# A node stage in a graph network: x shifted three turns ahead, q multiplied ahead of k and v

### What does this kernel compute?

```python
x = x + gat_conv(h, src, dst, W2, a_src2, a_dst2, b2)   # out / (s + EPS) + b2, added to x
h = jnp.maximum(_layernorm(x), 0.0)
q = (h @ Wq + bq).reshape(n, H, HD)                     # H = 8 heads, HD = 16
k = (h @ Wk + bk).reshape(n, H, HD)
v = (h @ Wv + bv).reshape(n, H, HD)
# the next stage gathers k and v by edge source and q by edge destination
```

### What was edited?

GpSimd shifts the x of three turns before the loop instead of two, and then stays three ahead. TensorE multiplies q before k and v, and SyncE stores q before k and v. VectorE adds the biases of k and v after the statistics of the turn ahead, and before its factors, instead of after the factors. ScalarE's copy of h_T waits for the product that now reads its buffer last (k and v).

```diff
@@ SyncE, in the loop over k @@
                         if there(k - 1):
+                            sp.wait_ge(q_ready, k)
+                            move_rows(sp, turn_rows(q_rows[0:N, :], k - 1), q[(k - 1) % 2], q_stored[(k - 1) % 2])
                             sp.wait_ge(kv_ready, 2 * k)
                             move_rows(sp, turn_rows(kv_rows, k - 1), kv[(k - 1) % 2], kv_stored[(k - 1) % 2])
-                            sp.wait_ge(q_ready, k)
-                            move_rows(sp, turn_rows(q_rows[0:N, :], k - 1), q[(k - 1) % 2], q_stored[(k - 1) % 2])
@@ GpSimd @@
                     pool.wait_ge(gat_in, 32)
-                    shift_x(0)
-                    shift_x(1)
+                    for n in range(3):
+                        shift_x(n)
                     pool.wait_ge(weights_ready, 1)
                     for n in range(TURNS):
-                        if n + 2 < TURNS:
-                            shift_x(n + 2)
+                        if n + 3 < TURNS:
+                            shift_x(n + 3)
                         add_bias(n)
@@ VectorE @@
                     for k in range(-1, TURNS + 1):
                         if there(k + 1):
                             new_x(k + 1)
+                        if there(k - 1):
+                            add_bias(k - 1)
+                        if there(k + 1):
                             norm.factors(dve, k + 1)
                         if k == 0:
...
-                        if there(k - 1):
-                            add_bias(k - 1)
@@ ScalarE, copy_h @@
-                        wait(act, q_projected, n - 1)
+                        wait(act, kv_projected, 2 * (n - 1))
@@ TensorE @@
                     def project(n):
                         pe.wait_ge(h_ready, n + 1)
+
+                        wait(pe, q_copied, n)
+                        for s in range(WIDE):
+                            last = nc.tensor.matmul(q_ps[0:NT, s, :], of_tile(h_T[n % 2], s), w_qkv[:, 0:C_IN], start=True, stop=True)
+                        last.then_inc(q_projected, 1)
+
                         for m in range(2):
 
                             wait(pe, kv_ready, 2 * (n - 1) + m + 1)
                             for s in range(2):
                                 last = nc.tensor.matmul(kv_ps[m][0:NT, s, :], of_tile(h_T[n % 2], 2 * m + s), w_qkv[:, C_IN:QKV], start=True, stop=True)
                             last.then_inc(kv_projected, 1)
-
-                        wait(pe, q_copied, n)
-                        for s in range(WIDE):
-                            last = nc.tensor.matmul(q_ps[0:NT, s, :], of_tile(h_T[n % 2], s), w_qkv[:, 0:C_IN], start=True, stop=True)
-                        last.then_inc(q_projected, 1)
```

### What did one profiled run look like?

One profiled execution on the slowest core, in us unless ns is written; L12 is line 12 of the kernel. 1 busy time (PEld: TensorE's weight loads), 2 busy tenths in 40 slices (PEclk: granted clock), 3 DMA queues, 4 the chain that ended last, 5 costly groups with the idle time before them and its releaser, 6 DMA issues. The chain is left out here.

```text
span 13279.4 us, 156644 instructions
## 1 busy us (share of the span) xinstructions
PE 7602.1 (57%) x35154; PEld 5563.5 (42%) x35154; DVE 6571.6 (49%) x24798; ACT 5905.8 (44%) x15606; POOL 8116.4 (61%) x8534
## 2 busy tenths in 40 slices
PE   3344334433434336566666669678777865555555
PEld 3333333323333336566666655455555542222223
DVE  4555555545555555666666667333334353333333
ACT  3555555445555554444444446344444443333333
POOL 4666666566666664566666643666666646666665
PEclk8555555555555557889999899676666676666666
DMA  4111111121111114444444433233323331111112
GB/s 86 28 28 27 27 28 28 35 48 27 28 28 27 28 28 130 127 134 135 135 134 137 134 110 101 85 91 91 94 91 91 94 92 46 47 47 47 46 47 58
DMA packets 760296, 944.32 MB, mean 71 GB/s; under 512 B 265792, under 2 KB 549264, under 8 KB 744635
## 3 DMA queue, kind: packets, MB, share of 16 engines
q0 software_dynamic: 292336, 548.21, 17.6%
q1 hardware_dynamic: 467036, 386.09, 9.8%
HBM read 860.14 MB, written 88.72 MB: 71 GB/s over the span
## 5 line engine op out<-in xcount | busy, mean ns | idle before, releaser
L1247 POOL DMA_INDIRECT rows<-table,src_idx x3322 | 3136.9, 944 | 1724.4 <-issue 941.8
L1443 PE MATMUL window<-hot,rows 128*66 128x128 f32 x6656 | 1679.0, 425 | 1412.1 <-ACT hot L1418 745.0
L1247 POOL DMA_INDIRECT rows<-kv_rows,src_idx x1661 | 1570.0, 945 | 999.3 <-issue 393.0
L1247 POOL DMA_INDIRECT rows<-zs_rows,src_idx x1661 | 1567.0, 943 | 841.2 <-issue 475.8
L1247 POOL DMA_INDIRECT rows<-h_rows,src_idx x1661 | 1567.0, 943 | 815.8 <-issue 488.1
L1443 PEld LDWEIGHTS window<-hot,rows 128*66 128x66 f32 x6656 | 1290.2, 226 | 1563.6 <-ACT hot L1418 805.8
L1418 ACT ACTIVATE hot<-hot,weight,minus 128x128 f32<-128x128 f32 x3328 | 1369.8, 482 | 793.7 <-DVE rescale L1385 411.6
L1348 DVE SCALAR_TENSOR_TENSOR acc<-acc,rescale,window 66x128 f32 x3328 | 1130.7, 340 | 1114.8 <-remote 865.6
L1326 DVE SCALAR_TENSOR_TENSOR picked<-iota_ps,local,acc 128x128 f32<-128x128 f32 x3328 | 1138.8, 342 | 486.6 <-issue 408.3
L2480 PE MATMUL window<-hot,rows 128*128 128x128 f32 x3328 | 726.2, 349 | 983.0 <-issue 823.1
L2450 DVE TENSOR_TENSOR acc<-acc,window 128x128 f32 x1664 | 479.8, 288 | 1606.1 <-remote 1174.2
(11 more groups left out here) (229 smaller groups left out, 14591.1 us busy)
## 6 DMA issues: line engine op xcount, KB each, us to landing
q_win<-q_rows SPq DMA_DIRECT2D x1664, 64.0 KB
start<-start_row SPq DMA_DIRECT2D x104, 1024.0 KB
rows<-table,src_idx POOLq DMA_INDIRECT x3322
rows<-kv_rows,src_idx POOLq DMA_INDIRECT x1661
rows<-zs_rows,src_idx POOLq DMA_INDIRECT x1661
rows<-h_rows,src_idx POOLq DMA_INDIRECT x1661
seg_start<-start_row SPq DMA_DIRECT2D x208, 64.0 KB
acc<-dst_row SPq DMA_DIRECT2D x10, 1250.0 KB, 6.1
```

Source lines behind the costliest of these rows:

```text
L1247: pool.indirect_dma_start(out=self.rows[slot][:, k, :], out_offset=None, in_=table[:, :], in_offset=bass.IndirectOffsetOnAxis(ap=src_idx[: ...
L1443: last = nc.tensor.matmul(window[0:ROW1, j, k % QUAD, :], gathers.of(g - 1)[:, k, :], hot[j][:, k % QUAD, :], start=True, stop=True)
```

### How fast was the old version?

| | |
|---|---|
| time, median of 3 runs | 13285.36 us (13284.78 to 13287.61) |
| profiled execution | 13281.19 us, span 13279.4 us |
| busy over the span: TensorE matmul / weight load | 7602.1 us (57%) / 5563.5 us (42%) |
| VectorE / ScalarE / GpSimd | 6571.6 us (49%) / 5905.8 us (44%) / 8116.4 us (61%) |
| first and last matmul group of the stage's projections | 5152.24 and 5298.35 us into the span |
| first instruction of the stage / first of the next | 5137.39 / 5305.53 us |

### What happened to the run time?

Change in run time: +0.15%.

The changed kernel takes 13,305.4 us (median of 32 runs) against 13,285.6 us (32 runs of the kernel before): the ratio is 1.0015, with a 95% interval of 1.0009 to 1.0020, so it is slower by 20 us (12 to 27). The forecast was 13,284.2 us.

The account below looks back on a forecast made before the run. The prediction took TensorE to set the stage's pace, with the swap and VectorE's removed wait worth nothing; only the drain's 1.2 us came off: 13,285.4 - 1.2 = 13,284.2 us, range 13,273 to 13,291.

Parts of the forecast that it names:

- TensorE sets the pace: Stage's steady part: TensorE, busy 128.76 of 130 us, bounds each turn of 5.92 us, its groups following without a gap.
- VectorE's wait of 0.78 us a turn for the shifted x was slack: VectorE in each turn: removing its 0.78 us wait gains nothing, as it then waits longer for the next convolution.
- the swap adds no wait to TensorE: TensorE's q group: q would start at about 5207.16, with h_T copied by 5206.35, 0.8 us earlier, so no wait.
- The step that failed: TensorE's turn in the stage: the change takes nothing from it, only swaps two groups; cost nothing.
- The drain: Stage's end: it runs over k and v instead of q's copy and bias, 1.2 us less.
- The rival on the slow side: Every turn: factors behind two bias additions make y late for its transpose; 34 us, 13,320 us; slower had chance 0.03.
- same: Whole kernel: outcome within 0.2% (26.6 us) of the time before, given chance 0.92.

Follow-up runs that it names:

- run 16: Not a follow-up run: "had run 16 matmul instructions" says what TensorE executed in a row before the clock fell.

### Why was the prediction wrong?

**The main cause.** The new order of TensorE's products puts the convolution and q next to each other, with no transposes between, and the clock granted to TensorE then falls to half in every second turn, from the eighth k/v group on, just when k and v are multiplied. A k/v group takes 3.67 us instead of 2.10. The swap of the products alone, put into the kernel before on a second chip, made the kernel longer by a factor of 1.0015 (1.0005 to 1.0024), as the whole change does, with a stage of 186.5 us; with the swap undone and the rest of the change kept, the stage took 169.0 us on the same chip, against 168.1 in the kernel before on the first.

**What was right.** That TensorE sets the pace: before, a turn was 5.92 us of TensorE's work without a gap. That VectorE's wait of 0.78 us a turn for the shifted x was slack: with the products in their old order and the rest of the change kept, it waited 1.61 us a turn for the convolution instead, and the ratio was 1.0005 (0.9995 to 1.0014). That the swap adds no wait to TensorE: it shows as busy for 130.00 of 130 us.

**The step that failed.** The prediction said that the change takes nothing from TensorE and only swaps two of its groups, so that a turn stays at 5.92 us. It carried the durations of the old order into the new one. The clock of 1.00 beside them was read as a property of the stage; it was a property of the order. Two terms were left at nothing:

- The clock. Eight k/v groups were slow after, one before, near the stage's end, the first group of the stage left aside. Seven groups at 3.67 - 2.10 = 1.57 us make 11 us, most of the 13.3 us by which the profiled stage grew.
- The transposes' place. Even at a full clock a turn takes 6.03 us instead of 5.92. The weight loads of the transposes begin 1.83 us behind those of k and v, where they began 1.73 behind those of q: 0.10 of the 0.11 us. 0.11 us in some 20 turns is 2 us. Before, then after (LDWEIGHTS is a weight load):

```profile
5208.89 1.92 PEld L1049 LDWEIGHTS q_ps<-w_qkv,h_T 128*125 128x125 f32 x8
5210.62 0.59 PEld L1057 LDWEIGHTS h_T_ps<-consts,y 125*128 125x128 f32 x4
```

```profile
5198.08 1.93 PEld L1051 LDWEIGHTS kv_ps<-w_qkv,h_T 128*125 128x125 f32 x8
5199.91 0.58 PEld L1059 LDWEIGHTS h_T_ps<-consts,y 125*128 125x128 f32 x4
```

**What the clock follows.** Moving q behind the transposes, still behind k and v, made q and the convolution neighbours the other way round: the stage took 187.3 us at a clock of 0.89. Keeping the new order and doubling q's columns, for nothing that is used, brought the clock back to 1.00 and the stage to 169.5 us. So it is not the place of q relative to k and v, nor a wait on another engine. In all three orders q, the transposes and the convolution lie between one k/v group and the next; the order that kept the clock has the transposes between q and the convolution, the two that lost it have them ahead of both. Before the fall at about 5204.3 us TensorE had run the convolution (129 columns) and q (128 columns) back to back, without idle time in the rows; with wider products in q's place there was no fall. That this neighbourhood and not some other feature of the order decides is what the three orders and the wide q agree on; other orders were not tried. Nor is the neighbourhood enough by itself: the same two groups stood side by side in the fast turns too (5208.17 to 5211.99 us), and the alternation began at the eighth k/v group after the change, at the second with the swap alone and at the sixth with q behind the transposes. Why it begins where it does stays open.

The Trainium skill, "TensorE: Matmul & The Clock Gate", section "HAM oscillation — how this bites in real kernels", describes a clock that goes up and down in a loop, and puts it down to idle gaps of TensorE between bursts. Here it went up and down with no gap in the rows, 130.00 of 130 us busy; the measurement decides. (The ends of matmuls in the rows are modelled, so pauses between single instructions of a group would not show.) The table of two states, full and half clock, that the Trainium skill gives in Part 1 of the same page agrees with the half-microsecond windows: 1.00 and 0.50, and values between only where a window holds the change.

**The drain.** The forecast was 1.2 us less, as the last addition to k and v is shorter than q's copy and addition. Lines of the stage's end, before and then after (SPq issues a store, and the load of the base is the next stage's first):

```profile
5295.67 0.58 ACT L1012 ACTIVATE h_T<-h_T_ps 128x500 f32<-128x500 f32 x1
...
5302.66 0.40 SPq L312 DMA_DIRECT2D q_rows<-q  x1
5305.53 0.52 SPq L1497 DMA_DIRECT2D base<-win_base  x2
```

```profile
5315.05 0.59 ACT L1013 ACTIVATE h_T<-h_T_ps 128x500 f32<-128x500 f32 x1 [1.71 <-PE h_T_ps L1059]
...
5321.05 0.41 SPq L312 DMA_DIRECT2D kv_rows<-kv  x1
5325.70 0.51 SPq L1499 DMA_DIRECT2D base<-win_base  x2
```

From the end of the last h_T copy to the last store's issue it is 5.4 us after and 6.4 before, 1.0 less, near the 1.2 forecast. But the last store is now that of k and v, with twice the bytes, and the next stage begins 4.65 us behind its issue instead of 2.87: SyncE waits 3.3 us for that store to land, where it waited 1.5 for q's. Together the drain is 0.8 us longer: the term had stopped at the store's issue.

**The range.** The rival on the slow side, factors that come late for the transpose, was not what happened: with the additions ahead of the factors and the products in their old order, TensorE's turns stayed at 5.92 us. The time of 13,305 us came from something that was in no term, and it lies outside the range. That it is still within 0.2% of the time before (26.6 us), the forecast's measure of "same", was luck: the stage is too small a part of the kernel for a miss of 21 us to show there. The three runs known before the change lay 3 us apart; over 32 runs the same kernel spreads over 35 us.

### What carries over to other kernels?

When TensorE sets the pace, the order of its groups is a cost of its own: read the granted clock by turn, and see which groups depend on it, before taking durations into a new order. Here two things kept the clock up: the transposes left between the two narrow groups, or one of these made wider at the same pace of its weight loads; whether that holds in other loops was not tried. A wait of an engine that is not the pacer is worth nothing, and a drain ends with the landing of the last store, so its bytes belong to the sum.

### What was not expected of the hardware?

- The clock halved while TensorE had no idle time in the rows. Before the fall it had run 16 matmul instructions of 128 and 129 columns in a row (5200.57 to 5204.39); the same 16 stood ahead of fast groups too.
- The half clock cost the wide products most. k and v (256 columns) went from 2.10 to 3.67 us, while in the slow start of the stage, at 0.50, the convolution took 2.17 to 2.20 us against 2.00 at 1.00. The convolution's eight weight loads took 1.91 us at either level.
- 256 columns cost hardly more than 128 at a full clock (2.10 against 1.99 us for eight instructions), and the eight weight loads ahead of either took 1.93 us: q with twice the columns made no longer turn than the 6.03 us of the new order.
- Once the clock had begun to fall, it did so in every second turn as long as the turns held a convolution: a fast and a slow turn together took 13.6 us (5204.23 to 5217.86), again and again. In the last two turns, without a convolution, it stayed at 1.00 (5310 to 5320 us).
